# Two coupled recurrences in a pipeline of chunks: four engines' programs written out over all chunks

### What does this kernel compute?

```python
# layer 0, each step t
a = xw_t + prev_h @ Wh                  # (16, 512) @ (512, 2048)
i, f, o = sigmoid(...), sigmoid(...), sigmoid(...); g = tanh(...)
next_c = f * prev_c + i * g
next_h = o * tanh(next_c)
# layer 1: 16-tap conv, projections, then per step
state = decay * state + dt * b_t * u_t
# layer 2: out = x @ (base + A B^T)
# layer 3, each step t
gate = sigmoid(h @ Wh.T + z_t @ Wz.T + b)
h_new = tanh(h * leak + gate * z_t)
x = x + L0(x); x = x + L1(x); x = x + L2(x); x = x + L3(x)
```

### What was edited?

The helper `iterations` no longer opens a loop: for each of the four engines it calls the body for c = 0 to 35 with a Python integer. Instructions and their order stay the same; each wait target and each DRAM index is a constant, and each program has about three times as many chunk bodies in it.

```diff
@@ -290,14 +290,9 @@
-        def iterations(engine, body):
-
-            for c in range(6):
-                body(c, c % 2)
-            with engine.Fori(6, NCH - 1, 2) as c:
-                body(c, 0)
-                body(c + 1, 1)
-            for c in range(NCH, NCH + 4):
+        def iterations(body):
+
+            for c in range(NCH + 4):
                 body(c, c % 2)
...
-            iterations(sync, body)
+            iterations(body)
...
-            iterations(pool, body)
+            iterations(body)
...
-            iterations(act, body)
+            iterations(body)
...
-            iterations(dve, body)
+            iterations(body)
```

### Where does the old version spend its time?

The page is one execution under the profiler, slowest core; times in us unless marked ns, Lnnn a source line. Parts: engine busy times, 40 slices in busy tenths (PEclk is TensorE's granted clock), DMA queues, the critical chain, the costliest instruction groups (busy, mean ns, idle before and its releaser), DMA issues.

```text
span 3249.9 us, 226869 instructions
## 1 busy us (share of the span) xinstructions
PE 2880.3 (89%) x102314; PEld 2152.5 (66%) x102314; DVE 2582.9 (79%) x7146; ACT 1708.7 (53%) x4791; POOL 1255.9 (39%) x1542
## 2 busy tenths in 40 slices
PE   1488999999999999999999999999999999999765
PEld 1355677777676777677667777766677767767553
DVE  4668888888888888888888888888888888888864
ACT  4446655555555555555555555555555555555532
POOL 0014434443443444434434444344344443443520
PEclk9999999999999999999999999999999999999875
DMA  6400000000000000000000000000000000000000
GB/s 265 152 17 17 17 18 24 24 18 24 18 24 19 24 25 24 18 24 24 18 18 25 24 25 18 24 23 20 18 24 25 24 18 24 18 25 18 17 16 15
DMA packets 17492, 98.61 MB, mean 30 GB/s; under 512 B 1840, under 2 KB 1840, under 8 KB 14528
## 3 DMA queue, kind: packets, MB, share of 16 engines
q1 hardware_dynamic: 16448, 83.51, 6.8%
HBM read 66.73 MB, written 16.78 MB: 26 GB/s over the span
## 4 chain that ended last, share of the span: by engine, by line
PE 60%; DVE 23%; ACT 8%; issue 6%; DMA 2%; DVEq 0%; POOL 0%; POOLq 0%; SPq 0%; ACTq 0%
PE p_fig L658 15%; PE p_fig L694 9%; PE p_fig L689 7%; PE p_m L723 5%; PE p_og L709 5%; PE p_og L666 5%; PE p_og L675 4%; PE p_og L700 4%; PE p_proj L606 4%; DVE gates_turned L1000 3%; DVE o_gate_turned L1006 2%; DVE p_c_pre_g L1023 2%; DVE states_split L1036 2%; DMA stage<-pieces_dram 2%; DVE fc_hl_ig_gz L1018 2%
## 5 line engine op out<-in xcount | busy, mean ns | idle before, releaser
L362 POOL TENSOR_TENSOR conv<-conv,conv_products 128x256 f32<-128x256 f32 x960 | 695.4, 738 | 1202.8 <-DVE o_gate_sums L1009 1113.6
L491 ACT ACTIVATE p_fig<-small_params 128x384 f32<-128x384 f32 x513 | 253.6, 494 | 924.5 <-DVE gates_turned L1000 917.5
L658 PE MATMUL p_fig<-wx_lo,x_split 128*32 128x384 bf16 x8192 | 427.8, 329 | 131.3 <-ACT p_fig L491 129.6
L1000 DVE STREAM_TRANSPOSE gates_turned<-p_fig 128x384 f32<-128x384 f32 x512 | 296.9, 580 | 248.2 <-PE p_fig L694 217.0
L694 PE MATMUL p_fig<-wh_hi,states_split 128*32 128x384 bf16 x8192 | 425.5, 327 | 24.9 <-DVE states_split L1036 23.8
L689 PE MATMUL p_fig<-wh_lo,states_split 128*32 128x384 bf16 x8192 | 426.2, 327 | 5.4 <-issue 1.4
L658 PE MATMUL p_fig<-wx_hi,x_split 128*32 128x384 bf16 x8192 | 422.6, 326 | 0.0
L509 ACT ACTIVATE conv_products<-stage,small_params 128x256 f32<-128x256 f32 x960 | 420.6, 497 | 0.0
L885 DVE SCALAR_TENSOR_TENSOR p_conv<-stage,small_params,p_conv 128x256 f32<-128x256 f32 x896 | 402.8, 477 | 0.0
L658 PEld LDWEIGHTS p_fig<-wx_lo,x_split 128*32 128x32 bf16 x8192 | 172.1, 96 | 290.4 <-ACT p_fig L491 169.5
L1036 DVE TENSOR_TENSOR states_split<-stage,states_split 128x128 bf16<-128x128 f32 (+1 forms) x566 | 294.6, 520 | 59.6
(11 more groups left out here) (160 smaller groups left out, 6348.8 us busy)
## 6 DMA issues: line engine op xcount, KB each, us to landing
stage<-pieces_dram SPq DMA_DIRECT2D x15, 2048.0 KB, 8.3
x_in<-xT_dram SPq DMA_DIRECT2D x34, 512.0 KB, 3.2
x_res<-xT_dram SPq DMA_DIRECT2D x32, 512.0 KB, 3.7
out_dram<-stage SPq DMA_DIRECT2D x32, 512.0 KB, 2.9
small_params<-small_dram SPq DMA_DIRECT2D x1, 620.0 KB, 3.3
conv_products<-cond_dram SPq DMA_DIRECT2D x1, 32.0 KB, 3.2
```

What stands on the lines that cost most here:

```text
L362: nc.gpsimd.tensor_tensor(t, t, prod[:, (n % RING) * C:(n % RING + 1) * C], ALU.add).then_inc(conv_add, 1)
L658: mm(rows(p_a, j, 0, NA), x_stat(pn, k, sn), gates(wx, a, k, j, 0, NA), start=False, stop=False, skip_group_check=True)
L1000: nc.vector.transpose(tza[:, :], p_a[:, 0:NA]).then_inc(a_turn, 1)
```

### What were the times without the change?

| | value |
|---|---|
| time, median of 3 runs | 3255.4 us (3255.07 to 3256.26) |
| the profiled execution: time, span | 3252.0 us, 3249.9 us |
| TensorE matmul busy | 2880.3 us, 89% of the span |
| VectorE busy | 2582.9 us, 79% |
| ScalarE busy | 1708.7 us, 53% |
| GpSimd busy | 1255.9 us, 39% |
| instruction queues q8 and q14 | 13.09 MB and 2.01 MB |

### What happened to the run time?

New time over old: 0.989, so faster.

| | before | after |
|---|---|---|
| time, median of 4 runs | 3255.83 us (3255.07 to 3258.19) | 3221.35 us (3213.45 to 3225.93) |
| ratio, 95% interval | | 0.989 (0.9866 to 0.9914) |
| the profiled execution: time, span | 3252.0 us, 3249.9 us | 3225.51 us, 3223.4 us |
| TensorE matmul busy | 2880.3 us | 2873.6 us |
| VectorE busy | 2582.9 us | 2532.0 us |

A forecast was written before the change was run, and what follows sets the result against it. No engine alone was taken to bound the kernel, but a chain of round trips from TensorE through VectorE and ScalarE. 3255.4 - 53 = 3202 us, with a few us held back 3205 us, range 3195 to 3224 us.

The forecast's parts named there:

- The comparison of written-out with looped chunks: Chunks 4 and 5, written out, against looped 6 to 31: 2.05 us a chunk cheaper, 53 us over 26 chunks.
- Where the cost comes from: VectorE's new-state addition, 0.45 us looped, 0.30 us outside: taken for register arithmetic, 2.4 us a chunk, partly swallowed by slack.
- The jump: VectorE's jump back in the loop costs 2.29 us of issue in every second chunk; a written-out program has none.
- Nothing charged for fetching the longer programs: Four engines' longer programs: 0 us, as in chunks 4 and 5; opposite case 13 stalls, 3285 us (slower: 0.05).
- The few us that the prediction held back for an unknown cause: Last loop chunks are slower than the first, perhaps for another cause: forecast set at 3205 instead of 3202 us.

### Why was the prediction right in its direction, and where its steps missed?

The forecast was 3205 us with a range of 3195 to 3224 us; measured were 3221.35 us. The time fell inside the range and near its slow end: 34.5 us were gained where some 50 were forecast. The direction came from comparing written-out with looped chunks and not from the explanation given for it, which named the wrong engine.

**What made the kernel faster.** In the loop GpSimd and VectorE work out the target of a wait with a register instruction ahead of it. GpSimd's convolution addition thereby started 0.52 instead of 0.37 us after the sums it waits for, and VectorE's addition on the path of the step is held until it ends (it ended 0.16 us after it, and took 0.30 us wherever no GpSimd instruction lay beside it), so it took 0.45 instead of 0.30 us. With GpSimd alone written out the kernel took 3244.24 us where the kernel before took 3267.27 us and the whole change 3235.23 us on the same chip: 23 of 32 us. With VectorE alone written out it took 3269.08 us against 3290.73 us on another chip: 22 us by the medians, 16 us by the ratio. These come from its own register instructions, 0.09 us a step, and its jump; no run parts the two. GpSimd's gain and VectorE's overlap: TensorE's wait for VectorE's new states in chunks 6 to 31 was 24.1 us before, 7.9 us with VectorE alone written out, 4.9 us with GpSimd alone and 0.8 us with the whole change.

**The comparison of written-out with looped chunks: right in kind, too large.** It said 2.05 us a chunk, from chunks 4 and 5 (90.95 and 90.77 us) against 92.91 us in the loop. The traces gave 0.96 us. Part of the error is the sample: the same two chunks with the same instructions took 92.44 and 91.54 us in the kernel after, and TensorE's issue idle (time in which it stood though nothing that the profile shows held it) in them was 1.3 us before and 4.3 us after. Two chunks in one execution carry an error of a microsecond each, as large as half of what was read from them, and 26 chunks multiplied it. The other part is the same idle time in chunks 6 to 31, which rose by 14 us, 0.5 us a chunk. This is the term of the sum that was mis-sized: 53 us against the 25 us between the traces.

**Where the cost comes from: wrong engine.** The prediction read 0.45 against 0.30 us at VectorE's addition as VectorE's own register arithmetic. With VectorE alone back in the loop the addition took 0.30 us, with VectorE alone written out 0.45 us. What VectorE's own registers did was to open a gap, 0.34 against 0.25 us between two instruction starts; the longer duration came from GpSimd, which held the instruction.

**The jump: overpriced.** 2.29 us in every second chunk would be 30 us. With the jumps away and the registers kept, the kernel gained 8 us (3282.85 against 3290.73 us). VectorE waits 1.41 us for TensorE in that step without a jump too, and TensorE, which has no jump, ran ahead and made the next step shorter: 5.15 instead of 5.77 us in the kernel before, so that a jump cost 0.95 us net.

**Nothing charged for fetching the longer programs: right for them, but TensorE's fetching was left out.** The programs on the smaller instruction queue fetched less, not more: q14 moved 1.10 MB instead of 2.01 MB, and with the registers kept but the jumps away 1.38 MB, so much of the excess seems to have been fetched anew behind jumps. But TensorE's own instruction fetches held it up: its issue idle in chunks 6 to 31 was 32.2 us against 18.3 us. Why it rose stays open: it rose as well in chunks 4 and 5, which the change doesn't touch. That part of it comes from the data transfers is shown. With these cut to an eighth the kernel after fell from 3235.23 to 3214.32 us and the stalls 4 to 5 us behind a transfer from 13.0 to 0.3 us. The few us that the prediction held back for an unknown cause were too few for this.

### What carries over to other kernels?

When an instruction's duration differs between two copies of the same code, look at what the other engines do in that moment before blaming its own engine: an engine off the critical path with a start 0.15 us later set the time here. Steps in which that engine does nothing are a ready comparison. A comparison inside one trace needs as many repetitions as its term is multiplied by; two chunks were too few for 26. Where the busiest engine runs a long straight program, count its mid-group stalls and lay them beside the times of bulk transfers; smaller transfers took 21 us off here, though in a kernel that leaves data out; whether moving them elsewhere does as much wasn't run.

### What was unexpected of the hardware?

- VectorE's addition with two SBUF inputs ended 0.16 us after GpSimd's addition when GpSimd's had started first, in all of 312 cases of the kernel before within 0.15 to 0.17 us; the hold shows as a longer duration (0.45 and even 0.74 us instead of 0.30 us) and not as idle time.
- TensorE stalled in the middle of a run of independent products for up to 1.4 us, and stalls recurred at the same place of the program in both kernels: in step 2 of chunk 17 for 1.21 us before and 1.22 us after, in chunk 10 for 0.97 and 0.86 us.
- Chips differ by more than the change gains: the same kernel before took 3255.83, 3267.27 and 3290.73 us. On the fastest of the three a 16 KB fetch of TensorE's instructions took 958 ns (median), on the next 1001 to 1025 ns, on the slowest 1058 to 1069 ns. The order is the same, and the same kernel after had 32.2 us of issue idle of TensorE in chunks 6 to 31 on the fastest chip and 39.5 us on the next, but no run here shows that this is the cause.
